# A mixture-of-experts layer whose shared chunks, routing steps and weight halves are interleaved anew, with later final norms

### What does this kernel compute?

```python
x = layernorm(query + attention(query))        # 16 heads of 128, causal, biases
shared = silu(x @ Ws_gate) * (x @ Ws_up) @ Ws_down          # inner width 352
scores = softmax(x @ W_router)                              # 8 experts
vals, idx = top_k(scores, 2)
h = silu(x @ We_gate[e]) * (x @ We_up[e])                   # inner width 176
routed = sum over the two experts of vals * (h @ We_down[e])
out = layernorm(x + routed + shared)
```

### What was edited?

Ahead of the routed tiles, the shared chunks, the turns of the tokens (`front`), the routing steps and the weight halves take another order on TensorE, ScalarE and VectorE. The moments of the last sequence's norm move from the end of the attention part to the start of VectorE's feed-forward part, and its norms on ScalarE stand behind the first silu instead of ahead of it. The table is made in three parts with chunks between them. Behind the routed tiles, ScalarE's later final norms move back by up to two places among the gate chunks; VectorE's order there is as before. No instruction is added or left out by the diff. Cut to its core:

```diff
-    TAIL += [dict(kind="moments", place=len(TAIL) + 2.5)]
...
-    FRONTS = [("T", 0), ("F", 6), ("F", 7)] + [("T", t) for t in range(1, TILES)]
+    FRONTS = [("T", 0), ("F", 6), ("T", 1), ("F", 7)] + [("T", t) for t in range(2, TILES)]
-        CONVERTED = [0, 3, 1, 2, 6, 5, 4]
+        CONVERTED = [0, 3, 1, 6, 2, 4, 5]
...
                 # TensorE
                 chunk(0, 0)
+                chunk(0, 1)
                 front("F", 6)
-                chunk(0, 1)
+                chunk(0, 2)
+                front("T", 1)
                 logits(6)
                 front("F", 7)
-                chunk(0, 2)
-                front("T", 1)
+                chunk(1, 0)
                 logits(7)
-                chunk(1, 0)
                 chunk(1, 1)
-                rt.rank(pe, LAST, rankB)
                 front("T", 2)
                 chunk(1, 2)
+                rt.rank(pe, LAST, rankB)
...
                 # ScalarE
-                rt.norm(act, LAST, 0)
-                rt.norm(act, LAST, 1)
                 gate_out(0, 0)
                 act_high(act, 0)
                 hidden_high(0, 0)
+                rt.norm(act, LAST, 0)
+                rt.norm(act, LAST, 1)
+                gate_out(0, 1)
+                hidden_high(0, 1)
                 high("F", 6)
                 rt.norm(act, LAST, 2)
                 rt.norm(act, LAST, 3)
-                gate_out(0, 1)
-                hidden_high(0, 1)
...
                 final_norm(0)
                 chunk(5, 1)
                 high("T", 6)
+                chunk(5, 2)
                 final_norm(1)
-                chunk(5, 2)
+                chunk(6, 0)
                 final_norm(2)
-                chunk(6, 0)
-                final_norm(3)
                 chunk(6, 1)
                 high("T", 7)
+                final_norm(3)
+                chunk(6, 2)
                 final_norm(4)
-                chunk(6, 2)
                 chunk(7, 0)
+                chunk(7, 1)
                 final_norm(5)
-                chunk(7, 1)
                 chunk(7, 2)
                 final_norm(6)
                 final_norm(7)
...
                 # VectorE
-                def tabulate():
+                def tabulate(part):
...
+                rt.add_moments(dve, LAST)
                 hidden_out(0, 0)
                 weight_low(dve, 0)
                 hidden_low(0, 0)
+                chunk(0, 1)
                 low("F", 6)
...
                 for part in range(0, 3):
                     rt.pick_part(dve, LAST, part)
-                hidden_out(1, 0)
-                for part in range(3, 8):
+                hidden_out(1, 1)
+                for part in range(3, 5):
                     rt.pick_part(dve, LAST, part)
-                hidden_low(1, 0)
-                for part in range(8, 10):
+                hidden_low(1, 1)
+                for part in range(5, 9):
                     rt.pick_part(dve, LAST, part)
-                add_shared(0)
-                for part in range(10, 15):
+                low("T", 2)
+                for part in range(9, 12):
                     rt.pick_part(dve, LAST, part)
-                chunk(1, 1)
+                hidden_out(1, 2)
+                for part in range(12, 15):
+                    rt.pick_part(dve, LAST, part)
+                hidden_low(1, 2)
                 rt.place_run(dve, LAST, rankB[:])
                 for part in range(6):
                     rt.place_part(dve, LAST, part)
-                low("T", 2)
-                weight_low(dve, 1)
-                chunk(1, 2)
-                weight_low(dve, 2)
-                tabulate()
                 chunk(2, 0)
                 add_shared(1)
                 weight_low(dve, 6)
+                tabulate(0)
                 chunk(2, 1)
                 low("T", 3)
-                weight_low(dve, 5)
+                weight_low(dve, 2)
+                tabulate(1)
                 chunk(2, 2)
+                weight_low(dve, 4)
+                tabulate(2)
                 chunk(3, 0)
                 add_shared(2)
-                weight_low(dve, 4)
+                weight_low(dve, 5)
```

More of the change, by code:

```diff
@@ L1289, in feed_forward @@
     EARLY = 4
-    FRONTS = [("T", 0), ("F", 6), ("F", 7)] + [("T", t) for t in range(1, TILES)]
+    FRONTS = [("T", 0), ("F", 6), ("T", 1), ("F", 7)] + [("T", t) for t in range(2, TILES)]
     front_no = {f: n for n, f in enumerate(FRONTS)}
-    half_of = {f: n % 2 if f[0] == "T" else 1 for n, f in zip((0, 1, 1, *range(2, TILES + 1)), FRONTS)}
+    half_of = {(kind, t): 1 if kind == "F" else (t + 1) % 2 if t else 0 for kind, t in FRONTS}
     with ExitStack() as st:
@@ L1640, in _ @@
                 rt.norm(act, LAST, 3)
-                gate_out(0, 1)
-                hidden_high(0, 1)
+                gate_out(0, 2)
                 act_high(act, 3)
-                high("F", 7)
-                gate_out(0, 2)
-                act_high(act, 1)
                 hidden_high(0, 2)
                 high("T", 1)
-                act_high(act, 2)
-                rt.exps(act, LAST)
+                act_high(act, 1)
+                high("F", 7)
                 chunk(1, 0)
                 rt.keep(act, LAST, 0)
+                rt.exps(act, LAST)
                 chunk(1, 1)
@@ L1656, in _ @@
                 chunk(1, 2)
+                act_high(act, 6)
                 chunk(2, 0)
-                act_high(act, 6)
+                act_high(act, 2)
                 chunk(2, 1)
                 high("T", 3)
+                act_high(act, 4)
+                chunk(2, 2)
                 act_high(act, 5)
-                chunk(2, 2)
-                act_high(act, 4)
                 chunk(3, 0)
@@ new lines, in tabulate @@
+                    if part == 0:
+                        dve.wait_ge(consts_set, 1)
+                        dve.tensor_copy(run_index[:], ends).then_inc(tabled, 1)
+                        link(dve.tensor_tensor(need[:], ends[0:1], rt.run0[0:1, :], ALU.subtract))
+                        link(dve.tensor_scalar(need2[:], need[:], 1.0 / P, 0.5 - 0.5 / P, ALU.mult, ALU.add))
+                        link(dve.tensor_scalar(need[:], need2[:], ROUND, 0.0, ALU.add, ALU.add))
+                        link(dve.tensor_scalar(need2[:], need[:], ROUND, 0.0, ALU.subtract, ALU.add))
+                        link(dve.tensor_tensor(tri[:], tri[:], need2[:].unsqueeze(1).to_broadcast([1, E, E]), ALU.mult))
+                        link(dve.reduce_sum(cum[:], tri[:], AX.X))
+                        link(dve.tensor_scalar(step[:], need2[:], -float(P), float(REGION), ALU.mult, ALU.add))
+                    elif part == 1:
+                        link(dve.tensor_tensor(past[:], jrow[:].unsqueeze(1).to_broadcast([1, E, MOST + 1]),
+                                               cum[:].unsqueeze(2).to_broadcast([1, E, MOST + 1]), ALU.is_ge))
+                        link(dve.reduce_sum(table[:, 1, :], past[:, 0:E - 1, :].rearrange("p e j -> p j e"), AX.X))
+                    else:
+                        link(dve.tensor_tensor(past[:], past[:], step[:].unsqueeze(2).to_broadcast([1, E, MOST + 1]), ALU.mult))
+                        link(dve.reduce_sum(table[:, 0, :], past[:].rearrange("p e j -> p j e"), AX.X))
+                        link(dve.scalar_tensor_tensor(table[:, 0, :], jrow[:], float(P), table[:, 0, :], ALU.mult, ALU.add))
+                        link(dve.tensor_scalar(table[:, 1, :], table[:, 1, :], float(PER), 0.0, ALU.mult, ALU.add))
+                        dve.tensor_copy(table_index[:], table[:]).then_inc(tabled, 1)
@@ L1793, in _ @@
                 hidden_low(0, 0)
+                chunk(0, 1)
                 low("F", 6)
-                chunk(0, 1)
+                hidden_out(0, 2)
+                weight_low(dve, 3)
+                hidden_low(0, 2)
+                low("T", 1)
                 rt.read_logits(dve, LAST, 0, logitB[:])
                 low("F", 7)
-                weight_low(dve, 3)
-                chunk(0, 2)
-                low("T", 1)
+                hidden_out(1, 0)
+                weight_low(dve, 1)
+                hidden_low(1, 0)
+                add_shared(0)
                 rt.read_logits(dve, LAST, 1, logitB[:, BANK // 2:])
```

### What did one profiled run look like?

How to read it: one execution, slowest core, us unless ns; L and a number is a source line. 1 busy time by engine, 2 the same in 40 slices (tenths; PEclk the granted TensorE clock), 3 DMA queues, 4 the chain that set the end, 5 groups by cost and what they waited for, 6 DMA issues and landing times. The chain is left out here.

```text
span 2213.3 us, 46949 instructions
## 1 busy us (share of the span) xinstructions
PE 2142.1 (97%) x13589; PEld 1922.5 (87%) x13589; DVE 1619.7 (73%) x4587; ACT 1271.8 (57%) x2775; POOL 831.3 (38%) x1020
## 2 busy tenths in 40 slices
PE   8999999999999999999999999999999999899985
PEld 6899989988888899898988899888888998789974
DVE  5777777778777777777787777777777777665555
ACT  4555555565655555656555555656555655556643
POOL 4333333343333633333234533433336332234442
PEclk9999999999999999999999999999999999999998
DMA  3100100100000111000000201000001000334351
GB/s 114 49 19 19 38 20 19 34 20 20 20 20 16 41 58 38 21 19 17 16 20 23 76 20 40 15 20 20 20 20 54 20 5 1 110 95 125 121 200 57
DMA packets 95407, 93.02 MB, mean 42 GB/s; under 512 B 7528, under 2 KB 86648, under 8 KB 95064
## 3 DMA queue, kind: packets, MB, share of 16 engines
q1 hardware_dynamic: 88712, 72.67, 11.1%
q0 software_dynamic: 6480, 17.77, 2.2%
HBM read 66.34 MB, written 25.12 MB: 41 GB/s over the span
## 5 line engine op out<-in xcount | busy, mean ns | idle before, releaser
L1133 POOL TENSOR_SCALAR probs<-probs,inverse 128x128 f32<-128x128 f32 (+7 forms) x512 | 381.5, 748 | 772.4 <-DVE inverse L1051 771.8
L960 ACT ACTIVATE probs<-banks,shift 128x128 f32<-128x128 f32 (+7 forms) x512 | 379.3, 741 | 248.5 <-DVE shift L1045 244.6
L966 ACT ACTIVATE probsT_high<-turnP 128x512 fp32r<-128x512 f32 (+2 forms) x640 | 323.1, 532 | 186.2 <-PE turnP L887 181.0
L1055 DVE TENSOR_TENSOR probsT_low<-turnP,probsT_high 128x512 fp32r<-128x512 f32 (+2 forms) x640 | 375.5, 604 | 22.9 <-ACT probsT_high L966 20.0
L887 PE MATMUL turnP<-ident,probs 128*128 128x128 f32 x2304 | 339.7, 272 | 0.0
L1042 DVE TENSOR_REDUCE row_max<-banks 128x1 f32<-128x128 f32 (+6 forms) x448 | 307.6, 687 | 0.2
L887 PEld LDWEIGHTS turnP<-ident,probs 128*128 128x128 f32 x2304 | 276.1, 141 | 30.0
L804 PE MATMUL unitP<-probsT_high,v_low 128*128 128x512 f32 (+2 forms) x640 | 253.6, 396 | 5.0 <-DVE probsT_low L1055 4.3
L877 PE MATMUL banks<-kT_high,qT_high 128*128 128x512 f32 (+2 forms) x768 | 235.6, 361 | 7.3 <-issue 2.9
L804 PE MATMUL unitP<-probsT_high,v_high 128*128 128x512 f32 (+2 forms) x640 | 230.2, 360 | 0.0
L804 PE MATMUL unitP<-probsT_low,v_high 128*128 128x512 f32 (+2 forms) x640 | 230.1, 359 | 0.0
(11 more groups left out here) (276 smaller groups left out, 5192.2 us busy)
## 6 DMA issues: line engine op xcount, KB each, us to landing
x_stage<-x_disp SPq DMA_DIRECT2D x71, 129.0 KB
raw_wqk<-in_L_attn_w_q SPq DMA_DIRECT2D x64, 128.0 KB, 2.2
raw_wqk<-in_L_attn_w_k SPq DMA_DIRECT2D x64, 128.0 KB, 2.2
raw_wv<-in_L_attn_w_v SPq DMA_DIRECT2D x32, 256.0 KB, 2.7
raw_wo<-in_L_attn_w_o SPq DMA_DIRECT2D x32, 256.0 KB, 2.7
w_routed<-y_rows SPq DMA_DIRECT2D x8, 1024.0 KB, 13.8
x_stage<-in_L_attn_query SPq DMA_DIRECT2D x8, 512.0 KB, 4.4
stream<-in_L_attn_query SPq DMA_DIRECT2D x4, 1024.0 KB, 6.6
```

The lines of the kernel that those rows point to most:

```text
L960: act.activation(probs[quad][:, i, 0:keys], slot[:, at0:at0 + keys], ACT.Exp, bias=shift[:, row:row + 1], scale=SCALE, accum_out=row_sum[: ...
L966: act.activation(high, source, ACT.Copy).then_inc(turn_high, 1)
L1055: dve.tensor_tensor(low, source, high.bitcast(F32), ALU.subtract).then_inc(turn_low_done, 1)
L1133: pool.tensor_scalar(r, r, inverse[:, row:row + 1], 1.0, ALU.mult, ALU.mult).then_inc(divided, 1)
```

### What were the times without the change?

| | before |
|---|---|
| median of three runs | 2213.08 us (2211.64 to 2215.32) |
| the profiled execution: its own time, and the span of its trace | 2215.14 us, 2213.3 us |
| TensorE busy | 2142.1 us (97%) |
| VectorE busy | 1619.7 us (73%) |
| ScalarE busy | 1271.8 us (57%) |
| GpSimd busy | 831.3 us (38%) |

### What did the forecast say?

TensorE was taken to bound the kernel except in the two reordered stretches, with VectorE and ScalarE setting the pace behind the experts' tiles; 15 + 3 = 18 us of 2213 gave 2195 us, likely 2188 to 2203.

### What happened to the run time?

Change in run time: -0.43%.

The changed kernel takes 2204.83 us, the median of seven runs (2199.85 to 2207.53), beside 2213.31 us before: a ratio of 0.9957 (95% interval 0.9945 to 0.9969), or 8.5 us less. Forecast were 18 us less.

The account below looks back on a forecast made before the run.

Parts of the forecast that it names:

- 15 behind the expert tiles: Behind the experts' tiles: with each norm a chunk or two later, the last moments end about 15 us earlier.
- 3 ahead of them: Ahead of the experts' tiles: about 3 us of gain left, with some 6 us of slack and slots 3 to 6 us later.
- the norms' places made VectorE wait: Behind the experts' tiles: norms ahead of gate chunks on ScalarE made VectorE wait four times for the silu, 15.3 us.
- its own queue bounds the stretch once they move: Behind the experts' tiles: the silu then waits only for ScalarE's 2.08 us of norm; VectorE's unchanged queue becomes the bound.
- stepping the queues through with the durations of the trace: Behind the experts' tiles: queues replayed with the old trace's durations; last moments about 15 us earlier, norm and store following unchanged.
- the shared chunks in front would end some 8 us earlier: Ahead of the experts' tiles: splitting the table, moving first norms and starting TensorE without the moments end shared chunks 8 us earlier.
- TensorE would start without waiting for the moments: Ahead of the experts' tiles: TensorE starts without waiting for the moments, one of three parts of the 8 us.
- the rows come later and hold the start of the expert tiles: Ahead of the experts' tiles: rows have only about 6 us of slack, and the new order makes slots 3 to 6 us later.
- the case of slots 20 us later: Ahead of the experts' tiles: sends and fetches delay the first expert tile some 15 us; about 2215 us; slower given 0.01.

### Why the direction was right and the size was wrong

The main cause of the outcome: the later final norms behind the expert tiles take away VectorE's waits for the silu, and nearly half of the time that this sets free is given back where VectorE then meets GpSimd's sums; the new order in front shows no gain. With the later norms alone the kernel took 2205.15 us and with the front order alone 2214.58, where the kernel before, run beside them, took 2214.16. The forecast was 18 us less, 15 behind the expert tiles and 3 ahead of them; the measured gain is 8.5.

- **That the norms' places made VectorE wait, and that its own queue bounds the stretch once they move: right.** VectorE's 15.3 us of waits for the silu vanished, and ScalarE waits for VectorE instead.
- **That this is worth 15 us, "stepping the queues through with the durations of the trace": the step that failed.** The stretch from the first gate product behind the expert tiles to the last moments went from 84.7 to 74.6 us, 10.1 us less. The queue kept its order but not its durations: those stepped through were of operations as they ran in the trace before. There, four of GpSimd's sums of the two experts' rows (2.3 us each) ran while VectorE stood waiting for the silu. With that wait gone, three sums run when VectorE wants to make a low half, which then takes 2.73 to 2.75 us in place of 0.69, and one more low half takes 2.35. These four are 7.8 us of new VectorE time; one operation that was held 2.25 us before is no longer. 15.3 - 7.8 + 2.25 = 9.8 us, against the 10.1 us measured. With the sums cut to 8 of 256 columns all low halves take 0.69 us, the stretch takes 67.0 us, and the kernel 2196.81 us. Much of the idle time that was counted as gain had been GpSimd's time.
- **That it is the sums that hold VectorE** is shown by that cut, and can also be read from the ends. A sum from 2148.13 us lasted 2.38 us, to 2150.51, and the low half that began at 2148.32 ended at 2151.05, 0.54 us behind it. The Trainium skill (SBUF — State Buffer, section "SBUF: two separate sides") says that VectorE and GpSimd share a pair of ports, for which a VectorE operation with two inputs in SBUF contends with a GpSimd operation that reads SBUF, and that the first to start keeps the pair for its whole instruction while the other stands still; the trace agrees.
- **That the shared chunks in front would end some 8 us earlier: wrong.** From the first gate product to the end of the last down product ahead of the expert tiles it was 71.6 us and is 70.3. That TensorE would start without waiting for the moments was right, and brought the first gate product 1.0 us forward; so the chunks end 2.3 us earlier in this execution, and less than 1 us earlier in two others with the same order in front (72.0 us with the front order alone, 71.7 us with GpSimd's sums cut). The wait of 7.90 us that ScalarE had for the experts' table in one piece came back as four of 3.2 to 4.3 us, since VectorE still has the same work in that stretch. With the low halves of the last four pieces of expert weights mostly left out, 7 us of VectorE's work, the chunks ended after 67.0 us.
- **That the rows come later and hold the start of the expert tiles: right, and by more than counted.** GpSimd could begin its sends 5.2 us later, counted from the first gate product (estimated were 3 to 6; the case of slots 20 us later, named as the strongest way to the other side, did not come), but the last send was 7.2 us later, as the 16 sends took 27.5 us in place of 25.6: four of them took 2.2 to 2.8 us while VectorE made low halves of weights, where in the kernel before three took 2.0 to 2.6 us and the usual send takes 0.96. The first turn of an expert tile's rows on TensorE came 70.8 us after the first gate product, 0.5 us behind the end of the chunks, so both have to come earlier for a gain of more than that. With VectorE spared most of the last four low halves of weights the sends shortened as well, and the kernel took 2200.22 us; with five small GpSimd operations set between the sends besides, it took 2206.78 us, and TensorE waited 5.34 us for the rows.
- **That 3 us are left in front: wrong, 0 was measured** (ratio 1.0000, 0.9991 to 1.0009). One price was not in the sum: from the first turn to the first gate product behind them, the expert tiles took 160.2 to 161.0 us in the four traces in which TensorE had waited for their rows, with a granted clock of 0.51 to 0.83 from 1960 to 1970 us (1.00 is 2.4 GHz, the upper of the two levels), and about 159 us in the three in which it had not, with a clock of 1.00. No run separates this clock from the waits for the next rows in the same stretch.

### What carries over to other kernels?

When a wait is taken away, look at what other engines did in it: an engine that seemed idle may have been out of another's way, and the durations of a trace hold only for the overlaps of that trace. An operation that is held shows as a longer duration and in no list of waits, so compare the least, the median and the most of a group (687, 692 and 2743 ns here). In these traces GpSimd's wide sums and VectorE's operations on two tensors in SBUF behaved as one queue where they met. Moving the sums to places where VectorE does not need two tensors was not tried. Before chunks are packed more tightly ahead of a stage, follow every path into that stage (here products and rows) and sum the work of the next bound engine over the stretch: moving it about does not shorten it.

### What was not expected of the hardware?

- An elementwise sum on GpSimd (128x1024, 2.4 us) held VectorE operations of 0.69 us for up to 2.06 us longer, three times at the same place of the pattern. VectorE's statistics, which read one tensor, kept to 1.41 us beside such a sum (2132.32 to 2135.29 us), as without one. But one tensor is no safe sign: in the kernel before, a small operation on a single tensor, 0.16 us elsewhere, took 2.42 us and ended at 2138.59 us, as two such sums that ran from 2132.21 to 2138.56 us had ended.

```profile
2136.17 2.42 DVE L1874 TENSOR_SCALAR spread<-moments 128x4 f32<-128x4 f32 x1
```

- It works the other way too, on the issue of a DMA: an indirect send that GpSimd usually issues in 0.96 us took 2.83 us beside a VectorE subtraction of 2.28 us. With four of VectorE's subtractions cut to a few columns, 16 sends took 21.8 us from first preparation to last issue; with them whole, 27.5 us.
